# The attention output projection moved into the tail of the cross-attention loop

### What does this kernel compute?

```python
# _L0_xattn_ref, H = 16 heads of D = 128
q = (hidden_states @ Wq).reshape(B, Sq, H, D)
k = (encoder_hidden_states @ Wk).reshape(B, Skv, H, D)
v = (encoder_hidden_states @ Wv).reshape(B, Skv, H, D)
q, k = rmsnorm(q, gq), rmsnorm(k, gk)
attn = softmax(einsum('bqhd,bkhd->bhqk', q, k) * scale)
out = einsum('bhqk,bkhd->bqhd', attn, v)
return out.reshape(B, Sq, H * D) @ Wo
...
x = x + _L0_xattn_ref(_layernorm(x), ctx_1024, ...)
x = x + _L0_attn_ref(_layernorm(x), W_qkv, W_out, b_out)   # qkv = x @ W_qkv; scale = max(abs(q)) / 448, of all of q
x = x + _L0_ffn_ref(_layernorm(x), W_gate, W_qkv)
```

### What does the change do?

`project` is gone. Its work stands in `cross_attention`, in the last steps of the last pair (`late`) and behind them (`end`), in the same block and with no block change between. Its tiles lie in buffers that the loop has finished with: the high and low parts of an item in slots of the exponentials, Wv in the context's buffer, Wo in buffers of the last batch. The first two quads' Wv turns and the first quad's matrix products stand in the loop's last four steps. The items are in another order: heads 0 to 7 for the first four pairs, then for the last four, then heads 8 to 15 for the first four pairs, then for the last four. The first four pairs' residual, LayerNorm and first transposes stand between the last items; the qkv matmuls alternate between two pairs of PSUM banks, and the qkv loop is written out. All weight loads start in the loop's last pair.

```diff
+        segments = [(0, 0), (1, 0), (0, 1), (1, 1), (2, 0), (3, 0), (2, 1), (3, 1)]
+        items = [(HB * q + j, g) for q, g in segments for j in range(HB)]
+        sums = (psS, psO)
+        def qkv_banks(n):
+            return (psK, psS)[n % 2]
+        def late(i, v):
+            return v - (TP - 4) if isinstance(i, int) and i == LAST and v is not None and v >= TP - 4 else None
         @block.tensor
...
+                l = late(i, v)
+                if l == 0:
+                    turn(0)
+                if l == 1:
+                    matrices(0)
+                if l == 2:
+                    turn(1)
...
+            def product(n):
+                h, g = items[n]
+                q, j = h // HB, h % HB
+                pe.wait_ge(W.wvol, made * (q + 1))
...
+                pe.wait_ge(W.ol, n + 1)
+                for c in range(WC):
+                    cols = slice(j * DIM + c * P, j * DIM + (c + 1) * P)
+                    for m, (w, x) in enumerate(((T.wkh, oh_of(n)), (T.wkl, oh_of(n)), (T.wkh, ol_of(n)))):
+                        last = nc.tensor.matmul(sums[g][:, c, :], wvo_of(w, q)[:, cols], x, ...)
...
+            def end(i, batch):
+                pe.wait_ge(W.vTl, 2)
+                denominators(i, batch, 1)
+                matrices(1)
+                segment(0)
+                turn(2)
+                turn(3)
+                segment(1)
+                segment(2)
+                matrices(2)
+                segment(3)
+                matrices(3)
+                segment(4)
+                segment(5)
+                product(HB * 6)
+                product(HB * 6 + 1)
+                turn_back(0)
...
+                turn_normed(0)
+                turn_normed(1)
+                product(HB * 7 + 3)
+                qkv_of(0)
+                turn_back(1)
+                for n in range(2, NPAIR):
+                    turn_normed(n)
+                    qkv_of(n - 1)
+                qkv_of(NPAIR - 1)
         @block.scalar
...
+                if l == 0:
+                    wo_high(0)
+                    v_high(0)
+                if l == 1:
+                    product_high(0)
+                if l == 2:
+                    wo_high(1)
+                    v_high(1)
...
         @block.vector
...
+                if l == 0:
+                    wo_low(0)
+                    v_low(0)
+                if l == 1:
+                    product_low(0)
+                if l == 2:
+                    wo_low(1)
+                    v_low(1)
...
-            project(nc, T, psum, dram)
             self_attentions(nc, T, psum, dram)
```

More of the change, by code:

```diff
@@ L583 @@
 KEY_SEMS = "x log guess squared scaled rest root"
+HEAD_SEMS = "wv wv3 wo0 wo1 wo23 wqkv wout bout vT vTh vTl woh wol wvo wvoh wvol oh ol out outTa outTd back x2 high low"
+OUT_SEMS = "stats moments x log guess newton root centred x2b lnT lnTh lnTl qkvmm qkv amax"
+QUADS = H // HB
+QUAD = HB * DIM
+O_SLOTS = 4
 def cross_attention(nc, T, psum, dram):
@@ new lines, in cross_attention, with o_slot, oh_of, ol_of @@
+        last_tile = sorted(max(t for t in range(TP) if PROB_SLOT[t] == slot) for slot in range(PROB_SLOTS))
+        def o_slot(n):
+            return probs(last_tile[n % O_SLOTS])
+        def oh_of(n):
+            return split[:, o_slot(n), 0:BANK]
+        def ol_of(n):
+            return split[:, o_slot(n), BANK:HQ]
+        def cut_up(x):
+            return x.rearrange("p (m q) -> p m q", q=SQ)
+        def weighed(h, g):
+            return T.queries[:, g * GP:(g + 1) * GP, :, h, :].rearrange("p n b q -> p (n b) q")
@@ L606, in done, with latents @@
+        segments = [(0, 0), (1, 0), (0, 1), (1, 1), (2, 0), (3, 0), (2, 1), (3, 1)]
+        items = [(HB * q + j, g) for q, g in segments for j in range(HB)]
+        sums = (psS, psO)
+        made = HB // PW
+        summed = [1 + max(n for n, (h, g) in enumerate(items) if g == half) for half in range(GROUPS)]
+        def latents(n):
+            return T.xs[:, n, :]
+        def qkv_banks(n):
+            return (psK, psS)[n % 2]
         def done(i, t, per, k=None):
@@ L771, in step, with turn @@
                         denominators(i, v // NT - 1, 1)
-            def end(i, batch, half):
-                if half:
-                    denominators(i, batch, half)
+                l = late(i, v)
[5 more added lines that the diff above has]
+                    turn(1)
+            def turn(q):
+                if q == 0:
+                    pe.wait_ge(S.ctl, done(LAST, TP - 1, 1))
+                    pe.wait_ge(W.wv, 16)
+                if q == 1:
+                    pe.wait_ge(W.vTl, 1)
+                if q >= 2:
+                    pe.wait_ge(S.dneg, batch_done(LAST, 1, 2))
+                if q == 3:
+                    pe.wait_ge(W.wv3, 16)
+                for h in range(HB):
+                    last = nc.tensor.transpose((psM if q == 3 else psT)[:, h * P:(h + 1) * P], wv_of(q)[:, h * P:(h + 1) * P], T.ident[:, :])
+                last.then_inc(W.vT, 1)
@@ new lines, in matrices @@
+            def matrices(q):
+                pe.wait_ge(W.vTl, q + 1)
+                pe.wait_ge(W.wol, q + 1)
+                for j in range(made):
+                    if q:
+                        pe.wait_ge(W.wvol, made * (q - 1) + j + 1)
+                    elif j:
+                        pe.wait_ge(S.kprod, done(LAST, TP - 1, GRAMS))
+                    else:
+                        pe.wait_ge(S.ksq, done(LAST, TP - 1, GRAM))
+                        pe.wait_ge(S.kprod, done(LAST, TP - 1, GRAMS))
+                    for m in range(PW):
+                        h = PW * j + m
+                        for n, (x, w) in enumerate(((vTh, qwh), (vTh, qwl), (vTl, qwh))):
+                            last = nc.tensor.matmul(psK[:, j, m * DIM:(m + 1) * DIM], vT_of(x, q)[:, h * P:(h + 1) * P],
+                                                    wo_split(w, q)[:, h * DIM:(h + 1) * DIM], start=(n == 0), stop=(n == 2))
+                    last.then_inc(W.wvo, 1)
@@ new lines, in turn_back @@
+            def turn_back(g):
+                pe.wait_ge(W.outTa, g + 1)
+                pe.wait_ge(W.outTd, g + 1)
+                banks = (psT, psM) if g == 0 else (psO[:, 0, :], psO[:, 1, :])
+                for j in range(GP // PW):
+                    for n in range(PW):
+                        for k in range(WC):
+                            pair = GP * g + PW * j + n
+                            last = nc.tensor.transpose(banks[j][:, (n * WC + k) * P:(n * WC + k + 1) * P], outT[:, k, pair * P:(pair + 1) * P], T.ident[:, :])
+                    last.then_inc(W.back, 1)
@@ new lines, in turn_normed, with qkv_of @@
+            def turn_normed(n):
+                pe.wait_ge(W.centred, n + 1)
+                if n >= 2:
+                    pe.wait_ge(W.lnTl, n - 1)
+                for k in range(WC):
+                    last = nc.tensor.transpose((psT, psM)[n % 2][:, k * P:(k + 1) * P], xn[:, n % GP, k, :], T.ident[:, :])
+                last.then_inc(W.lnT, 1)
+            def qkv_of(n):
+                pe.wait_ge(W.lnTl, n + 1)
+                if n == 0:
+                    pe.wait_ge(W.low, 1)
+                    pe.wait_ge(W.wvol, made * QUADS)
+                if n == 1:
+                    pe.wait_ge(W.outTd, 1)
+                if n >= 2:
+                    pe.wait_ge(W.amax, n - 1)
+                out = qkv_banks(n)
+                for cols, bank in ((slice(0, 2 * DIM), out[:, 0, :]), (slice(2 * DIM, 3 * DIM), out[:, 1, 0:DIM])):
+                    m = 0
+                    for k in range(WC):
+                        for x, w in ((xTh, wqkvh), (xTh, wqkvl), (xTl, wqkvh)):
+                            last = nc.tensor.matmul(bank, x[:, n % 2, k * P:(k + 1) * P], w[:, k * 3 * DIM:(k + 1) * 3 * DIM][:, cols],
+                                                    start=(m == 0), stop=(m == 3 * WC - 1))
+                            m += 1
+                last.then_inc(W.qkvmm, 1)
@@ new lines, in segment @@
+            def segment(k):
+                for n in range(HB * k, HB * (k + 1)):
+                    product(n)
+            def end(i, batch):
[15 more added lines that the diff above has]
+                turn_back(0)
+                product(HB * 6 + 2)
+                product(HB * 6 + 3)
+                product(HB * 7)
+                product(HB * 7 + 1)
+                product(HB * 7 + 2)
+                turn_normed(0)
[7 more added lines that the diff above has]
+                qkv_of(NPAIR - 1)
@@ new lines, in v_high, with product_high @@
+            def v_high(q):
+                act.wait_ge(W.vT, q + 1)
+                if q == 0:
+                    act.wait_ge(S.kprod, done(LAST, TP - 1, GRAMS))
+                if q >= 2:
+                    act.wait_ge(W.wvo, made * (q - 1))
+                nc.scalar.activation(vT_of(vTh, q), (psM if q == 3 else psT)[:, :], ACT.Copy).then_inc(W.vTh, 1)
+            def product_high(q):
```

(172 more changed lines are left out.)

379 lines of the change are left out of this document (106 added, 273 removed).

### What did one profiled run look like?

How to read it: one execution, slowest core, us unless ns; L and a number is a source line. 1 busy time by engine, 2 the same in 40 slices (tenths; PEclk the granted TensorE clock), 3 DMA queues, 4 the chain that set the end, 5 groups by cost and what they waited for, 6 DMA issues and landing times. The chain is left out here.

```text
span 1560.5 us, 29355 instructions
## 1 busy us (share of the span) xinstructions
PE 1449.9 (93%) x6176; PEld 979.3 (63%) x6176; DVE 1303.4 (84%) x2125; ACT 1160.6 (74%) x4831; POOL 939.3 (60%) x1474
## 2 busy tenths in 40 slices
PE   5997999999999999999999999999999996865886
PEld 4664666666666666666666666666666655643554
DVE  6876889898988898898889888988989875556985
ACT  5886878878877888788778878787888765334763
POOL 4002778787877888787888778787878770010000
PEclk9998999999999999999999999999999998986997
DMA  3000000000000000000000000000000002000000
GB/s 138 33 1 1 1 5 18 20 4 22 1 22 2 22 1 22 10 13 22 1 22 1 22 2 22 2 21 15 9 22 1 23 13 77 0 0 1 7 7 14
DMA packets 9817, 25.04 MB, mean 16 GB/s; under 512 B 736, under 2 KB 6144, under 8 KB 9520
## 3 DMA queue, kind: packets, MB, share of 16 engines
q1 hardware_dynamic: 9648, 23.49, 4.1%
HBM read 22.44 MB, written 1.05 MB: 15 GB/s over the span
## 5 line engine op out<-in xcount | busy, mean ns | idle before, releaser
L710 PE MATMUL psK<-wkh,c_cTh 128*124 128x512 f32 x832 | 509.9, 613 | 5.9 <-DVE c_prod L901 3.2
L901 DVE TENSOR_TENSOR c_prod<-psK,c_c 124x512 f32<-124x512 f32 x624 | 427.5, 685 | 65.9 <-PE psK L710 62.4
L1060 POOL TENSOR_TENSOR c_acc<-c_acc,c_prob 123x1024 f32<-123x1024 f32 (+1 forms) x192 | 458.7, 2389 | 0.6 <-ACT c_prob L803 0.4
L730 PE MATMUL psO<-c_prob,raw 123*128 123x512 f32 (+1 forms) x832 | 424.8, 592 | 0.0
L797 ACT ACTIVATE c_unused<-c_prod 124x128 f32<-124x128 f32 x832 | 247.5, 299 | 112.7 <-DVE c_prod L901 112.7
L918 DVE TENSOR_TENSOR c_prob<-psS,c_ss 124x512 f32<-124x512 f32 x416 | 287.1, 690 | 51.6 <-PE psS L721 34.5
L710 PE MATMUL psK<-wkl,c_cTh 128*124 128x512 f32 x832 | 329.1, 396 | 0.0
L803 ACT ACTIVATE c_prob<-c_prob,shift 124x1024 f32<-124x1024 f32 x208 | 239.0, 1149 | 59.6 <-DVE c_prob L918 48.7
L908 DVE TENSOR_REDUCE c_ss<-c_prod 124x8 f32<-124x1024 f32 x208 | 253.8, 1220 | 7.2
L789 ACT ACTIVATE c_unused<-psK 124x128 f32<-124x128 f32 x832 | 218.1, 277 | 52.9 <-PE psK L710 37.1
L710 PEld LDWEIGHTS psK<-wkh,c_cTh 128*124 128x124 f32 x832 | 154.6, 186 | 143.4 <-issue 88.6
(11 more groups left out here) (306 smaller groups left out, 2344.3 us busy)
## 6 DMA issues: line engine op xcount, KB each, us to landing
raw<-in_ctx SPq DMA_DIRECT2D x16, 799.5 KB
raw<-in_L_xattn_Wq SPq DMA_DIRECT2D x3, 512.0 KB, 9.3
xs<-in_x SPq DMA_DIRECT2D x1, 1024.0 KB, 5.8
big<-in_L_xattn_Wk SPq DMA_DIRECT2D x1, 1024.0 KB, 8.5
qkv<-in_L_xattn_Wo SPq DMA_DIRECT2D x1, 1024.0 KB, 6.2
out<-s_y SPq DMA_DIRECT2D x8, 128.0 KB, 1.7
raw<-in_L_xattn_Wv SPq DMA_DIRECT2D x1, 832.0 KB, 4.3
big<-in_L_ffn_W_qkv SPq DMA_DIRECT2D x1, 768.0 KB, 12.6
```

Of the source, the lines that this page charges most:

```text
L710: last = nc.tensor.matmul(psK[0:ROWS, c % 2, :], x[:, slot, :], w[:, cols], start=(n == 0), stop=(n == len(terms) - 1))
L730: nc.tensor.matmul(psO[:, half, :], raw[0:rows, b, tile, :], prob[0:rows, probs(v), half * BANK:(half + 1) * BANK], start=(tile == 0), sto ...
L901: nc.vector.tensor_tensor(prod[:, k % 2, c - GRAM, :].rearrange("p (h c) -> p h c", c=CD), psK[0:ROWS, c % 2, :].rearrange("p (h c) -> p h ...
L1060: nc.gpsimd.tensor_tensor(acc[0:rows, batch % 2, :], acc[0:rows, batch % 2, :], prob[0:rows, probs(s), :], ALU.add).then_inc(S.acc, 1)
```

### How long did it take before?

| | before |
|---|---|
| time, median of 3 runs | 1562.52 us (1562.05 to 1564.42) |
| the profiled execution: time | 1562.37 us |
| the profiled execution: span | 1560.5 us |
| PE, DVE, ACT, POOL busy | 1449.9, 1303.4, 1160.6, 939.3 us |
| mean granted TensorE clock | 0.971 |

### What happened to the run time?

The kernel now needs 2.3% less time.

The changed kernel takes 1528.47 us (median of 4 runs, 1526.53 to 1528.95) against 1563.47 us of the kernel before, run beside it. The ratio is 0.9774 with a 95% interval of 0.9757 to 0.9791, so it is 35.0 us faster. The profiled execution has a span of 1524.8 us against 1560.5 us, and a mean granted clock of 0.982 against 0.971.

A forecast was written before the change was run, and what follows sets the result against it. The products were taken as bound by TensorE, the old qkv stage by handing over between engines. Savings of 13 + 18 = 31 us plus 2 us gave 1562.5 - 33 = 1529.5 us; predicted 1529 us, range 1518 to 1542 us.

The forecast's parts named there:

- The block change that goes and the first quad, made in the loop's last steps, save about 13 us: Between the last denominators and the products: wait removed, most of the first quad's making hidden or moved, saving about 13 us.
- the 7.3 us wait: From the last denominators (1287.1 us) to Wv's first turn (1294.4 us): TensorE idle for block change and semaphores; to be removed.
- the 11 us: After the wait, the first quad is made at granted clock 0.61; most was to be hidden or moved into the drain.
- The drain gets 3 us longer: In the loop's drain: 3 us given back because the first quad's work lengthens it.
- The products stay, TensorE bound: The 51 us of products: TensorE, busy 47.84 us, bounds them; its work is unchanged, so no saving was counted.
- The qkv stage goes at VectorE's pace, 22 us instead of 40, and 2 us more are saved by reading banks once: LayerNorm and qkv after the products: VectorE sets the pace, saving 18 us, plus 2 us for maxima reading banks once.
- The first four pairs' norms hide under the products: In the products: these norms run there, taking some 6 us off VectorE's 25.59 us in the qkv stage.
- Ending slower, by ScalarE and VectorE chained by each other's waits: In the last pair: the tail's waits cost drain and products some 40 us, giving about 1570 us; chance of slower 0.03.

### Why was the prediction right?

The prediction was 1529 us within 1518 to 1542 us, and the kernel took 1528.47 us, 35.0 us less than before (ratio 0.9774, 0.9757 to 0.9791). The main cause: the projection used to stand between two block changes, and its qkv stage handed every pair in one row from engine to engine through one pair of PSUM banks. Run as the loop's tail, its first product starts 17.6 us earlier (1308.8 to 1291.2 us of the span); with its bank pairs alternating and half of its norms under the products, it takes 26.5 us instead of 45.2 us from the last product to the self-attention. With the block change put back, the first quad of Wv and Wo taken out of the loop's last steps, a single pair of banks and the norms behind the last item, all at once, the kernel took 1563.58 us, as before.

- *The block change that goes and the first quad, made in the loop's last steps, save about 13 us.* Right in kind, a little small. The first product came 17.6 us earlier and the products took 1.7 us longer, 15.9 us net. With the block change alone put back the kernel took 1536.61 us, 8.1 us more than changed; with the first quad alone taken out of the loop's last steps it took 1535.56 us, and its self-attention started 4.9 us later. Some 5 us of the gain stayed with both undone. 1.1 us of it is that no second setting of semaphores stands between the blocks; the rest goes with a table load of 1.28 us on ScalarE that is gone and with the first items, which are now cut behind two quads, before behind three. I had not seen these steps; they were inside the 7.3 us wait and the 11 us that I hoped to hide.
- *The drain gets 3 us longer.* It got about 2 us longer, read from the last context product: 1283.0 to 1284.1 us in the three kernels without the quad in the drain, 1286.2 us in the changed one and 1285.6 to 1288.0 us in the four others with it.
- *The products stay, TensorE bound.* Right: no wait is left in 49 us, and the work of VectorE in them (38.35 us busy) hid under it.
- *The qkv stage goes at VectorE's pace, 22 us instead of 40, and 2 us more are saved by reading banks once.* The size was right, the reason in part wrong. The forecast was VectorE's 25.59 us less 6 us of norms and plus 3 us at the end, which is 22.6 us. The stage took 23.3 us to the last maximum, and by the last product and the self-attention's start 18.7 us were saved, not 20. The step that failed is the binding engine with the 2 us that hung on it: for the last pairs TensorE had no wait at all and gave the pace of 2.34 us per pair, while VectorE idled 1.0 to 1.6 us ahead of each maximum. Nor was each bank read twice before: two instructions took the maxima, each of one bank, for 8.8 us in all, and one instruction for both banks takes 7.6 us. That is 1.2 us less work on an engine that waits; what it saved by itself was not tried. The pace needs the second pair of banks: with it alone taken away TensorE waited 1.77 us in each pair for the maximum of the pair before, a pair took 4.33 us and the kernel 1544.04 us, 15.6 us more than changed. But the banks are not the whole of it. In the kernel before VectorE was busy for 2.9 us in each pair of 4.0 us, because each pair's norm was worked out in the same loop, so a second pair of banks alone could not have brought 2.34 us.
- *The first four pairs' norms hide under the products.* Right: put behind the last item they cost 8.3 us (1536.76 us). The new item order serves that: with the items in quad order, which leaves four items and not eight to hide under, the kernel took 1532.22 us, 3.8 us more.
- *The clock.* A rival explanation is that most of the gain is TensorE's clock: the mean granted clock rose from 0.971 to 0.982. It falls. In the kernel before, the 11 us ahead of the products had 0.61 and the 40 us of the qkv stage 0.91; had TensorE been busy in all of both, that would be 11 x 0.39 + 40 x 0.09 = 7.9 us, an upper bound by estimate, of the 34.6 us by which the self-attention started earlier. With the block change alone put back, the low clock (1.2 of 2.4 GHz, after 5.42 us of an idle TensorE) added 1.1 us in the products and some 0.8 us in the second quad's matrices, about 2 us of 8.
- *Ending slower, by ScalarE and VectorE chained by each other's waits.* It did not happen: TensorE's waits from 1287 to 1340 us are 0.29 and 0.56 us.

Each undone alone, the block change, the first quad's place, the second pair of banks and the norms' place cost 7.9, 4.9, 15.9 and 8.1 us by the self-attention's start. They add to 36.8 us, and the change gave 34.6 us. That they nearly agree is partly luck: with all four undone 5 us of the front stayed, and the tail was 5.7 us worse than the old one. That the time came out so near to the forecast is luck too, since misses cancel: the first product came 17.6 us earlier and not 13, the products took 1.7 us longer where nothing was counted, and the stage behind them saved 18.7 us and not 20.

### What carries over to other kernels?

Between two blocks of a kernel look for three prices, not one: the engines' wait for the slowest, the first work of the next block that could have stood in the drain of the last, and the low clock behind the gap. In a stage of many short pairs, count the row of matmul, copy and reduction through one buffer (here 4.3 us) against the longest engine alone (2.3 us): a second buffer can buy the difference for every pair, if no engine is busy for longer than that in a pair. In the old loop VectorE was (2.9 us), so its norms had to be moved as well. And order the items so that one half is complete early enough for its follow-up to fit under the rest: here eight items of 1.4 us were enough, and with four the kernel took 3.8 us more.

### What did the runs show of the hardware?

VectorE and GpSimd held each other up when both worked on SBUF operands. The timeline of both engines in the changed kernel's drain, for the first quad and for the second, and VectorE's same instruction later, with GpSimd idle:

```profile
1276.57 2.38 POOL L1529 TENSOR_TENSOR c_acc<-c_acc,c_prob 123x1024 f32<-123x1024 f32 x1
...
1277.75 2.29 DVE L1299 TENSOR_TENSOR c_qwl<-c_low,c_qwh 128x1024 fp32r<-128x1024 f32 x1
...
1278.92 1.19 POOL L1510 TENSOR_TENSOR c_ss<-c_ss 124x16 f32<-124x16 f32 x1
...
1284.69 2.36 POOL L1529 TENSOR_TENSOR c_acc<-c_acc,c_prob 123x1024 f32<-123x1024 f32 x1 [1.24 <-ACT c_prob L1027]
...
1285.60 2.54 DVE L1299 TENSOR_TENSOR c_qwl<-c_ch,c_qwh 128x1024 fp32r<-128x1024 f32 x1 [1.29 <-ACT c_qwh L1100]
...
1298.52 1.21 DVE L1299 TENSOR_TENSOR c_qwl<-c_prod,c_qwh 128x1024 fp32r<-128x1024 f32 x1
```

The subtraction takes 2.29 us beside GpSimd's addition and 1.21 us alone. It ends 1.09 us after the addition does (1280.04 and 1278.95 us), as if it had only then begun; and GpSimd's next instruction on 16 columns, of a median of 0.22 us, takes 1.19 us and ends with the subtraction (1280.11 us). The second quad's subtraction took 2.54 us and again ended 1.09 us after GpSimd's addition (1288.14 and 1287.05 us); it took 1.23 us where the quad was cut behind the loop. The Trainium skill, page SBUF — State Buffer, section Terms, says that the two engines share a pair of ports which one instruction holds to its end while the other engine is fully blocked; by that rule, the trace agrees. It may be a part of what the quad in the drain costs; that was not tried.
